# SyncE's register reads and stores, A21, T4 and 32 bytes: five small moves in a two-layer kernel

### Which function is being tuned?

```python
# layer 0, H = 1024
expert = jnp.argmax(opcode_onehot, axis=-1)
up = jnp.einsum('bsd,bhd->bsh', x, W_up[expert]) + bu[:, None, :]
gate = jnp.einsum('bsd,bhd->bsh', x, W_gate[expert]) + bg[:, None, :]
hidden = jax.nn.silu(up) * gate
x = x + jnp.einsum('bsh,bdh->bsd', hidden, W_down[expert]) + bd[:, None, :]
# layer 1, rank R = 16, SCALING = 2
out = jnp.einsum('btc,oc->bto', x, W_base) + b_base
h = jnp.einsum('btc,erc->bter', x, As)
lora = jnp.einsum('bter,eor,be->bto', h, Bs, w)
x = x + out + lora * SCALING
```

### Which lines change?

SyncE no longer reads all expert and batch numbers at the head of a tile and no longer stores the finished tile at its end. It stores it behind the first load of weights of the next tile, and reads the numbers behind the loads 0, 1 and 4; only the last tile of the main loop is stored at its end. A21's two stores are issued one slice earlier, ahead of the layer's, and count on a semaphore of their own; the engines that overwrite the layer's sources wait for the other four stores where they overwrite them. In the two layer slices ScalarE drains half ahead of five. T4 of y is summed and split in the fifth slice instead of the third and fourth. r1 takes 32 bytes ahead of w_raw and l_bias 32 less, so w_raw, w_hi, w_lo, d_hi, d_lo and w_bias lie 32 bytes further in SBUF, and everything from r_hi to r_kinds lies where it was.

```diff

+        r1 = sb("r1", [P, 8])[:, 0:4]
         w_raw = sb("w_raw", [P, RING, W_ROW])
         w_hi = sb("w_hi", [P, RING, W_DOWN], F32R)
...
         w_bias = sb("w_bias", [P, NJ, NBIAS])

-        l_bias = sb("l_bias", [P, 16])[:, 0:DC]
+        l_bias = sb("l_bias", [P, 8])[:, 0:DC]
         r_hi = sb("r_hi", [P, R_MATS], F32R)
         r_lo = sb("r_lo", [P, R_MATS], F32R)
...
         r8 = sb("r8", [P, 8, E])
         r_kinds = sb("r_kinds", [P, 3, KINDS, E])
-        r1 = sb("r1", [P, 4])
         table = sb("table", [1, TABLE], I32)

...
         routing, onehot_ok, ranks_ok, places_ok = sem("routing"), sem("onehot_ok"), sem("ranks_ok"), sem("places_ok")
         numbers_ok, slots_ok, experts_ok, table_ok = sem("numbers_ok"), sem("slots_ok"), sem("experts_ok"), sem("table_ok")
-        l_sum, l_hi_ok, l_ok, l_out = sem("l_sum"), sem("l_hi_ok"), sem("l_ok"), sem("l_out")
+        l_sum, l_hi_ok, l_ok, l_out, a21_out = sem("l_sum"), sem("l_hi_ok"), sem("l_ok"), sem("l_out"), sem("a21_out")
         lw_in, plain_in = [sem(f"lw_in{part}") for part in range(len(L_PARTS))], sem("plain_in")
         w_in = [sem("w_in0"), sem("w_in1")]
...

             def keep_a21():
+                sp.wait_ge(l_ok, 9)
                 for half, rows in enumerate((x_hi, x_lo)):
-                    sp.dma_start(a21[half], rows[:, X_T4, :].bitcast(F32)).then_inc(l_out, 16)
+                    sp.dma_start(a21[half], rows[:, X_T4, :].bitcast(F32)).then_inc(a21_out, 16)

             def load_layer(k, m):

                 sp.wait_ge(prod1_ok, NR * k + LAYER_AT[m])
-                sp.wait_ge(l_out, 96)
+                sp.wait_ge(l_out, 64)
                 slot = LAYER_AT[m] % RING
                 for part, (first, end) in enumerate(L_PARTS):
...
                         load_blocks(after, k % NJ, sums_after)
                     if j == 5:
+                        keep_a21()
                         keep_layer(0, y_hi)
                     if j == 6:
                         keep_layer(1, y_lo)
-                        keep_a21()

             def whole(k, first, tail):
                 t = k + 1
-                here, after, ahead = expert(t), expert(t + 1), batches(t + 1, G, PAD)
+                here = expert(t)
                 sums_here = sums_of(here)
-                if not tail:
-                    sums_after = sums_of(after)
-                back = batches(k, G, PAD)
-
+                stored_slice, stored_count = sp.snap(NR * k), sp.snap(DC * k)
                 last_slice, drained = sp.snap(NR * k + NR), sp.snap(DC * k + DC)
-                sp.compute_val(last_slice)
-                sp.compute_val(drained)
+                for count in (stored_slice, stored_count, last_slice, drained):
+                    sp.compute_val(count)
                 for j in range(NJ):
                     m = j + LOAD
-                    plain = tail and m >= NJ
                     if j == 3:
                         load_layer(k, 0)
...
                         load_plain_layer(1, x_lo, w_lo)
                     raw_free(t, j)
-                    if plain:
+                    if tail and m >= NJ:
                         load_plain(after, m % NJ)
                     else:
                         load_blocks(here if m < NJ else after, m % NJ, sums_here if m < NJ else sums_after)
-                sp.wait_ge(gate2_ok, last_slice)
-                sp.wait_ge(table_ok, 1)
-                sp.wait_ge(o_ok, drained)
-                sp.wait_ge(table_ok, 1)
-                store(G, back)
+                    if j == 0 and not first:
+                        back = batches(k - 1, G, PAD)
+                        sp.wait_ge(gate2_ok, stored_slice)
+                        sp.wait_ge(table_ok, 1)
+                        sp.wait_ge(o_ok, stored_count)
+                        sp.wait_ge(table_ok, 1)
+                        store(G, back)
+                    if j == 1:
+                        ahead = batches(t + 1, G, PAD)
+                    if j == 4:
+                        after = expert(t + 1)
+                        if not tail:
+                            sums_after = sums_of(after)
+                if tail:
+                    back = batches(k, G, PAD)
+                    sp.wait_ge(gate2_ok, last_slice)
+                    sp.wait_ge(table_ok, 1)
+                    sp.wait_ge(o_ok, drained)
+                    sp.wait_ge(table_ok, 1)
+                    store(G, back)

             def tile(t, n, back):
...
                         split_block(t, X_B22)

-                        act.wait_ge(l_out, 96)
+                        act.wait_ge(a21_out, 32)
                         split_block(t, X_T4)
                     if i == 3:
-                        for q in (X_T3, X_T1, X_T2, X_T4):
+                        for q in (X_T3, X_T1, X_T2):
                             split_y_block(k, q)
                     if after is not None:
                         weights(t if i < NR - 1 else t + 1, after, W_PLAIN if tail and i == NR - 1 else W_DOWN,
                                 (i + 1) % RING)
+                    if j is None:
+                        act.wait_ge(gate2_ok, r)
+                        act.wait_ge(chain6_ok, r + 1)
+                        nc.scalar.activation(half[:, :], chain[:, 0:HALF], ACT.Identity, bias=bias_m).then_inc(half_ok, 1)
                     act.wait_ge(up2_ok, r)
                     act.wait_ge(prod5_ok, r + 1)
...
                     else:
                         nc.scalar.activation(five[:, :], gate_ps[:, 0:HALF], ACT.Copy).then_inc(five_ok, 1)
-                    act.wait_ge(gate2_ok, r)
-                    act.wait_ge(chain6_ok, r + 1)
-                    nc.scalar.activation(half[:, :], chain[:, 0:HALF], ACT.Identity, bias=bias_m).then_inc(half_ok, 1)
+                        act.wait_ge(gate2_ok, r)
+                        act.wait_ge(chain6_ok, r + 1)
+                        nc.scalar.activation(half[:, :], chain[:, 0:HALF], ACT.Identity, bias=bias_m).then_inc(half_ok, 1)
+                    if layer_m == 0:
+                        split_y_block(k, X_T4)
                     if after is not None:
                         weights_down(after)
                     if i == 1:
+                        if first:
+                            act.wait_ge(l_out, 64)
                         split_y_block(k, X_B11)
                     if i == 2:
...
                     if j is None:
                         m = LAYER_AT.index(i)
+                        if m == 0:
+                            y_token_sum(k, 3)
                         if i == NR - 1 and not tail:
                             split_block(t + 1, X_T3)
...
                         nc.vector.tensor_tensor(o_sb[:, 0:2, m, :], by_batch(other[:, 0:HALF], 2),
                                                 by_batch(one[:, :], 2), ALU.add).then_inc(gate1_ok, 1)
+                        if m == 0:
+                            y_low_block(k, X_T4)
                         weights_down(s_after, after)
                         dve.wait_ge(half_ok, r + 1)
...

                     if i == 3:
+                        if first:
+                            dve.wait_ge(l_out, 64)
                         y_low_block(k, X_B11)
                     if i == 5 and not tail:
...
                     if i == 0 and first:
                         split_block(t, X_B22)
-                        dve.wait_ge(l_out, 96)
+                        dve.wait_ge(a21_out, 32)
                         split_block(t, X_T4)
                     if i == 1:
...
                         y_token_sum(k, 2)
                     if i == 3:
-                        for q in (X_B21, X_B22, X_T3, X_T1, X_T2, X_T4):
+                        for q in (X_B21, X_B22, X_T3, X_T1, X_T2):
                             y_low_block(k, q)
                         weigh_a(k, G)
...
                     if i == 1:
                         y_token_sum(k, 1)
-                    if i == 2:
-                        y_token_sum(k, 3)
                     if j == NJ - 1:
                         split_next(t + 1, X_B11, tail)
```

### Where does the old version spend its time?

One profiled execution on the slowest core, in us unless ns is written; L12 is line 12 of the kernel. 1 busy time (PEld: TensorE's weight loads), 2 busy tenths in 40 slices (PEclk: granted clock), 3 DMA queues, 4 the chain that ended last, 5 costly groups with the idle time before them and its releaser, 6 DMA issues.

```text
span 2652.5 us, 56059 instructions
## 1 busy us (share of the span) xinstructions
PE 2571.3 (97%) x17912; PEld 2395.1 (90%) x17912; DVE 1984.1 (75%) x3235; ACT 1543.8 (58%) x2892; POOL 330.2 (12%) x388
## 2 busy tenths in 40 slices
PE   6999999999999999999999999999999999999998
PEld 4899888988889899999999999999999999999898
DVE  5787888888888778787778787778787774544555
ACT  3566566665566666666666666666666663444454
POOL 3333333333333300000000000000000000000000
PEclk9999999999999999999999999999999999999999
DMA  6767777777777755555555555555565554344454
GB/s 217 261 242 252 257 272 269 245 257 250 273 267 248 255 186 199 201 195 186 194 188 194 203 196 184 194 189 192 194 207 174 194 196 150 120 129 127 146 168 151
DMA packets 270442, 545.08 MB, mean 205 GB/s; under 512 B 66096, under 2 KB 71344, under 8 KB 270256
## 3 DMA queue, kind: packets, MB, share of 16 engines
q1 hardware_dynamic: 251808, 476.98, 53.2%
q0 software_dynamic: 18432, 67.12, 7.1%
q10 hardware_dynamic: 144, 0.28, 0.0%
HBM read 472.95 MB, written 71.30 MB: 205 GB/s over the span
## 4 chain that ended last, share of the span: by engine, by line
PE 67%; SPq 11%; issue 7%; DVE 6%; DMA 6%; ACT 3%; DVEq 0%; ACTq 0%
PE y_ps L568 6%; PE y_ps L570 6%; PE y_ps L569 6%; PE up_ps L568 6%; PE up_ps L570 5%; PE up_ps L569 5%; PE gate_ps L568 5%; PE gate_ps L569 5%; DMA w_bias<-we_dram 5%; PE gate_ps L570 5%; PE pair_ps L568 4%; PE pair_ps L570 4%; PE pair_ps L569 4%; SPq L347 4%; SPq L380 2%
## 5 line engine op out<-in xcount | busy, mean ns | idle before, releaser
L1125 DVE TENSOR_TENSOR w_lo<-w_raw,w_hi 128x1792 fp32r<-128x1792 f32 (+1 forms) x281 | 513.4, 1827 | 226.1 <-ACT w_hi L808 222.1
L808 ACT ACTIVATE w_hi<-w_raw 128x1792 fp32r<-128x1792 f32 (+1 forms) x281 | 428.7, 1526 | 90.5 <-DMA w_bias<-we_dram 89.3
L568 PE MATMUL up_ps<-x_hi,w_hi 128*128 128x256 f32 (+2 forms) x1328 | 389.7, 293 | 44.0 <-ACT half L941 27.3
L568 PE MATMUL y_ps<-hid_hi,d_hi 128*128 128x512 f32 (+2 forms) x1120 | 423.2, 378 | 5.4 <-DVE hid_lo L1125 5.3
L570 PE MATMUL y_ps<-hid_hi,d_lo 128*128 128x512 f32 (+2 forms) x1120 | 420.9, 376 | 0.0
L569 PE MATMUL y_ps<-hid_lo,d_hi 128*128 128x512 f32 (+2 forms) x1120 | 420.3, 375 | 0.0
L570 PE MATMUL up_ps<-x_hi,w_lo 128*128 128x256 f32 (+2 forms) x1328 | 383.5, 289 | 0.0
L569 PE MATMUL up_ps<-x_lo,w_hi 128*128 128x256 f32 (+2 forms) x1328 | 383.5, 289 | 0.0
L568 PE MATMUL gate_ps<-x_hi,w_hi 128*128 128x256 f32 (+2 forms) x1120 | 325.9, 291 | 2.0 <-DVE gate L1378 1.9
L569 PE MATMUL gate_ps<-x_lo,w_hi 128*128 128x256 f32 (+2 forms) x1120 | 325.1, 290 | 0.0
L570 PE MATMUL gate_ps<-x_hi,w_lo 128*128 128x256 f32 (+2 forms) x1120 | 324.3, 290 | 0.0
(11 more groups left out here) (209 smaller groups left out, 6081.3 us busy)
## 6 DMA issues: line engine op xcount, KB each, us to landing
w_raw<-we_dram SPq DMA_DIRECT2D x433, 256.0 KB, 2.9
w_raw<-sums SPq DMA_DIRECT2D x208, 512.0 KB, 3.8
w_raw<-we_dram SPq DMA_DIRECT2D x208, 384.0 KB, 4.4
x_raw<-xt_dram SPq DMA_DIRECT2D x132, 256.5 KB
made<-we_dram POOLq DMA_DIRECT2D x64, 512.0 KB, 4.1
sums<-made POOLq DMA_DIRECT2D x64, 512.0 KB, 4.9
out<-late SPq DMA_DIRECT2D x128, 256.0 KB, 4.9
w_hi<-layer SPq DMA_DIRECT2D x105, 256.0 KB, 4.2
```

Source lines behind the costliest of these rows:

```text
L568: nc.tensor.matmul(ps, left_hi, right_hi, start=start, stop=False, skip_group_check=more)
L808: nc.scalar.activation(out, raw, ACT.Copy).then_inc(done, 1)
L1125: nc.vector.tensor_tensor(out, raw, hi, ALU.subtract).then_inc(done, 1)
```

### What were the times without the change?

| | |
|---|---|
| time, median of 3 | 2658.46 us (2657.06 to 2666.08) |
| profiled execution, its own time | 2654.31 us |
| its span | 2652.5 us |
| TensorE matmul busy | 2571.3 us (97%) |
| TensorE weight load busy | 2395.1 us (90%) |
| VectorE busy | 1984.1 us (75%) |
| ScalarE busy | 1543.8 us (58%) |
| GpSimd busy | 330.2 us (12%) |
| mean granted TensorE clock | 0.998 |
| DMA | 545.08 MB, mean 205 GB/s |

### Faster or slower?

Run time went down by 1.6%.

The changed kernel takes 2616.94 us (2616.25 to 2617.06, 4 runs) against 2657.76 us (2655.70 to 2666.08, 4 runs) of before. The ratio is 0.984, 95% interval 0.9819 to 0.9861.

The account below looks back on a forecast made before the run. The prediction took TensorE to bound the kernel, with only its stalls to be bought back. Its terms, 32 + 9 + 3 + 4 = 48 us less some 3 us for new small waits, gave 2613 us, range 2598 to 2636.

Parts of the forecast that it names:

- SyncE's part at the seam of two tiles: Seam of two tiles: loading weights ahead of the store and most register reads ends TensorE's third-slice wait; 32 us counted.
- The layer slices' half: Layer slices: half no longer stands behind five, taking most of another 11.4 us of waits; 9 us counted.
- both engines have room in the fifth slice: Fifth slice: both engines were said to have room for T4 behind their weights; no size of its own.
- T4's own term: Third and fourth slice: T4 leaves, where DVE's y_lo holds o_ps for 10.5 us; 3 us counted.
- A21: At the start: storing A21 earlier and alone ends ScalarE's 4.2 us wait and TensorE's 4.5 us stall; 4 us counted.
- The 32 bytes: Operands in SBUF: their 32 byte shift counted as nothing, since weight loads from every tile already took 188 ns.
- the strongest way to be wrong: Shifted weight buffers slow transfers or engines' reads a few per cent, every slice awaits its split; about 2675 us; slower 0.05.

### Why the time came out as predicted, though three terms did not

The change took 40.8 us off (2657.76 to 2616.94), where 45 were forecast. The direction and the main cause were right. That the total came so near was luck: a gain that was 23 us larger than counted, gains of 16 us that in sum did not show in the time, and a cost of 11 us that was counted as nothing offset each other. The kernel before took 2660.1 us, with SyncE's moves alone 2605.3, with everything but the 32 bytes 2606.0, and the whole change 2616.9.

**The main cause: SyncE's part at the seam of two tiles.** The prediction said that the store and the register reads ahead of a tile's first weight load made the fourth slice's weights late, that ScalarE's half came late with them, and that TensorE stood for it in the third slice. That was right. With only SyncE's whole tile changed in the kernel before, the time was 2605.3 us, 55 less than the 2660.1 of the kernel before timed beside it, and the third slice shrank from 10.19 to 7.86 us in tiles 2 to 11 and from 8.88 to 7.71 in tiles 14 to 25. The wait for half went from 38.8 to 4.2 us, all of it in the first tile.

The term was mis-sized: 32 us were counted, and 55 were had by the times, 47.5 by the spans of the two profiles (2652.5 and 2605.0). The 32 were one row of waits. The slices' lengths show more: the third slice alone gives 41 us over the 26 tiles (2.33 in each of ten, 1.17 in each of twelve, 3.3 in the other four), and the fourth another 4 in tiles 2 to 11. Three more costs of the same delay stand in other rows of the third slice: a second wait of 4.7 us in 24 times, for VectorE's up2; a slower first matmul behind each stall (the mean of the 1328 matmuls of that group fell from 293 to 289 ns, 5.3 us); and 2.4 us less waiting for hid_lo. These rows overlap and add up to more than the slice gave, so the length of the slice is the measure.

**Which of SyncE's two moves.** The prediction put it on both and did not part them. Either almost suffices. With the reads alone moved the kernel took 2614.2 us, ratio 0.9838 (0.9822 to 0.9855); with the store alone moved 2603.7 us, ratio 0.9797 (0.9776 to 0.9818), as good as both. The traces show why. In tiles 14 to 25 SyncE has some 5.2 us between the last load that it issues in a tile and the moment when the buffer for the next one is free; with store and reads in between, the next load went out after 10.7. That was 5.45 us after its buffer was free. It goes out 2.17 us after it with the store alone moved and 0.22 us after it with the reads alone moved, and the third slice is 7.71 and 7.73 us long: of the delay, the first two microseconds cost TensorE nothing. The two differ in tiles 2 to 11, the stretch in which GpSimd's transfers run too: the tile is 80.13 us long with the reads moved, 78.93 with the store moved and 79.72 with both. Why the store alone does best there is not shown.

A register read costs SyncE 0.64 us, from the start of one to the start of the next; ten of them stood at the head of a tile, and nine were moved. That agrees with the Trainium skill, page "DMA: Bandwidth & Descriptors", section "Latency and other measured facts", which puts the least that a `tensor_load` costs at about 600 ns. In the trace the load instruction itself shows 0.26 us; the rest are the register and check instructions around it and the steps between them.

**The layer slices' half and T4.** The prediction counted 9 us for draining half ahead of five and 3 us for T4. Half's waits did go, from 11.4 to 0.2 us. But with both put back in the changed kernel it took 2620.8 us, only 3.8 more, and the tile of the main loop was hardly longer (78.62 against 78.50 us in tiles 14 to 25, 80.21 against 80.30 in tiles 2 to 11). The step that failed is that both engines have room in the fifth slice: the tenth slice gained 0.26 and 0.20 us per tile and the fifth, into which T4's sum and splits came, lost 0.25 and 0.08, and small waits grew (hid_lo 7.1 to 8.3 us, one 2.2 to 3.5). The two moves were not parted; that the fifth slice's loss is T4's is read from the slices. T4's own term rested on a row of 10.5 us of waits for y_lo, of which 5.3 lie behind the main loop, where T4 is not made. In the fourth slice TensorE's matmuls stood for y_lo 2.1 us before and 3.0 after: that wait was not shortened.

**A21.** The prediction gave its earlier store 4 us at the start. ScalarE's 4.2 us wait for it is gone, and with it TensorE's 4.5 us stall. It was not tried alone. With A21, half and T4 on top of SyncE's part, and no shift, the kernel took 2606.0 us against 2605.3 for SyncE's part alone, which is within the scatter of either; so the three together can't be told from nothing in the time. The traces say more of A21. In the five profiled kernels that have it the first slice of the first main-loop tile is 13.7 to 13.8 us long and that tile 87.5 to 90.4; in the five that do not, 18.9 to 20.2 and 91.1 to 95.3. Four microseconds are about the right size, then, if one execution of each kernel is trusted.

**The 32 bytes.** The prediction counted the shift as nothing, on the ground that weight loads from every tile took 188 ns. That step failed: the equal times only showed that all pairs of operands lay well in the old layout, not that the layout doesn't matter. With the shift the weight loads among the products on moved tiles take 191 ns and the 128x256 matmuls 283 instead of 280, so nearly every slice gets longer, and the sixth, which waits for nothing, by 0.10 us. The changed kernel without its shift took 2606.0 us, 10.9 less; the kernel before with the shift alone 2670.6 us, ratio 1.0041 (1.003 to 1.0053). This is part of what was feared as the strongest way to be wrong, but by another path: no split had to be waited for, TensorE itself was slower. An estimate from the mean durations, 25 us, was itself too high: matmuls overlap, and a longer mean is not a longer spacing. By the slices' lengths it is 0.72 us per tile in tiles 14 to 25 (78.50 - 77.78) and 0.53 in tiles 2 to 11 (80.30 - 79.77), about 15 us over the 26 tiles, and the tiles behind the main loop, with 128x384 matmuls of 335 instead of 338 ns, give 1.5 back.

**Why 32 bytes matter.** It is the distance between the stationary and the moving operand of a product. With 64 bytes ahead of the weights and 32 ahead of the rest, the distance was that of the changed kernel, and the loads stayed at 191 ns and the time at 2618.7 us. With 32 bytes ahead of both, the weights lay where the change put them, the distance was that of before, and the loads took 188 ns and the kernel 2605.4 us. What is slow is the product, not the reading of a moved tensor: in the changed kernel a load of r, which did not move, takes 191.0 ns right behind a product with the new distance, and a load of w, which did move, 187.7 ns right behind a product of hid and d, a 128x512 one and so not among the slowed. The Trainium skill, page "TensorE: Matmul & The Clock Gate", section "Step-by-step: what each phase is for", says that TensorE reads the two operands over two independent ports and that loading weights takes no read bandwidth from the running matmul. The runs here show a small dependence on where the two lie all the same, some 3 ns for a load and the matmul beside it; here the measurement decides. Which distances are good beyond the two tried, and why the 128x384 matmuls and the 128x512 ones on d_lo (396 to 391 ns) gain by the distance that costs the 128x256 ones time, stays open.

### What carries over to other kernels?

A queue engine that issues everybody's loads has a critical stretch at each loop seam: put stores and register reads behind the first load of the next iteration, and moving one of them may be enough, when what is left fits into the time until the buffer is free. Size such a fix by the length of the slice that waits, not by the one row of waits that names it; and when a wait's row shrinks, look for its time in the neighbouring slices and under "issue" before booking it as a gain. When a change also moves buffers, compare the mean time of one weight load and one matmul, shape by shape, for tiles that moved and tiles that didn't.

### What did the runs show of the hardware?

- 32 bytes more between the stationary and the moving operand made back-to-back 128x256 matmuls take about 2.4 ns longer each (0.10 us in a slice with 42 of them), and the weight loads of 128 columns among them 191 instead of 188 ns, in a kernel where TensorE is busy 98% of the time; 10.9 us in all. The 128x384 matmuls took 335 instead of 338 ns at the same distance.
- A register read from SBUF by SyncE costs 0.64 us of its queue, of which the trace shows 0.26 us as the load.
- The stores of a tile landed in 2.4 us (median) in the changed kernel and 4.9 before. The place behind the next tile's first load is not enough for it: with the store there and the reads at the head it was 4.7. In that kernel the store followed the load's last issue by 0.3 us, in the changed one by 2.9 us.
